# Attention values and denominators in 64x64 tiles, and ternary weights by way of int32

## What was changed

Values and denominators are now computed in 64x64 tiles, eight matmuls to a group in place of four. They go in two rounds: in the first, one half of the key rows feeds the values and the other half the denominators; in the second the halves are swapped. A later group's scores stand between the two rounds; a semaphore makes the second round wait for the first. The last two groups keep the old form.

The ternary step was a comparison with minus half the mean (a bf16 tensor) and then an instruction with two input tensors. Now the first instruction multiplies by the mean's reciprocal and writes int32 in place over the f32 unit, and the second clips that to -1 and 1 and writes fp8.

```diff
+            def weigh_half(gg, crossed, opens, closes):
+
+                hp, qd, kt = GROUPS[gg]
+                n, j = columns(gg)
+                for r in range(2):
+                    rows = slice(64 * r, 64 * r + 64)
+                    for s in range(2):
+                        cols = slice(64 * s, 64 * s + 64)
+                        if (r == 0) != crossed:
+                            mm = E.matmul(ps_o[cols, j:512], v_sb[rows, hp, kt, cols], p_sb[rows, gg % 3, s, 0:n],
+                                          start=opens, stop=closes)
+                        else:
+                            mm = E.matmul(ps_den[cols, j:512], ones_bf[rows, :], p_sb[rows, gg % 3, s, 0:n],
+                                          start=opens, stop=closes)
+                return mm
...
             for gg in range(NG + LAG):
-                if gg < NG:
-                    scores(gg)
-                if gg >= LAG:
-                    weigh_values(gg - LAG)
+                w = gg - LAG
+                if w < 0:
+                    dots(gg)
+                    biases(gg)
+                elif gg < NG:
+                    opens, closes = first_of_quarter(w), last_of_quarter(w)
+                    if opens:
+                        dots(gg)
+                        wait_weights(w)
+                        weigh_half(w, w % 2 == 1, True, False).then_inc(t_hf, 1)
+                        biases(gg)
+                    else:
+                        wait_weights(w)
+                        weigh_half(w, w % 2 == 1, False, False).then_inc(t_hf, 1)
+                        dots(gg)
+                        biases(gg)
+                    E.wait_ge(t_hf, w + 1)
+                    weigh_half(w, w % 2 == 0, False, closes).then_inc(t_pv, 1)
+                else:
+                    weigh_whole(w)
+                if w >= 0:
                     if gg - LAG in SMALL_AT:
                         for n in SMALL_AT[gg - LAG]:
                             small(n)
...
-                E.tensor_scalar(th[:, mat:mat + 1], mw[:, mat:mat + 1], 0.5, None, OP.mult)
-                E.tensor_scalar(nth[:, mat:mat + 1], mw[:, mat:mat + 1], -0.5, None, OP.mult).then_inc(v_mean, 1)
+                E.reciprocal(inv[:, mat:mat + 1], mw[:, mat:mat + 1]).then_inc(v_mean, 1)
                 E.wait_ge(v_mean, mat + 1)
...
-            def below(u):
+            def scaled(u):
                 _, mat, i = unit(u)
-                k = u - 96
                 if i == 0:
                     mean_of(mat)
                 E.wait_ge(l_ch[SLOT[u]], 16 * TURN[u])
-                if k >= 2:
-                    unit_done(E, u - 2)
-                E.tensor_scalar(c1[:, k % 2, :], held(u), nth[:, mat:mat + 1], None, OP.is_lt).then_inc(v_c1, 1)
+                E.tensor_scalar(held(u).bitcast(I32), held(u), inv[:, mat:mat + 1], None, OP.mult).then_inc(v_c1, 1)
...
-                E.scalar_tensor_tensor(dst, held(u), th[:, mat:mat + 1], c1[:, k % 2, :], OP.is_gt, OP.subtract,
-                                       saturate=False).then_inc(v_wu, 1)
+                E.tensor_scalar(dst, held(u).bitcast(I32), 1.0, -1.0, OP.min, OP.max,
+                                saturate=False).then_inc(v_wu, 1)
...
-                below(u)
+                scaled(u)
                 if u > 96:
                     ternary(u - 1)
```

More of the change, by code:

```diff
@@ L191, in build @@
         l_w2, p_w2 = sems("l_w2", 2), sem("p_w2")
+        t_hf = sem("t_hf")
         t_s, a_exp, t_pv, a_ln, a_rec, a_osb, p_o = (sem("t_s"), sem("a_exp"), sem("t_pv"), sem("a_ln"),
@@ L230, in build @@
             ("nbx", [128, NT], F32, 4), ("st6", [128, 2, 12], F32, 4), ("wacc", [128, 3, 32], F32, 4),
-            ("wsum", [128, 3], F32, 4), ("mw", [128, 3], F32, 4), ("th", [128, 3], F32, 4), ("nth", [128, 3], F32, 4),
+            ("wsum", [128, 3], F32, 4), ("mw", [128, 3], F32, 4), ("inv", [128, 3], F32, 4),
             ("mv1", [128, 2], F32, 4), ("rs1", [128, 1], F32, 4), ("mv2", [128, 2], F32, 4), ("rs2", [128, 1], F32, 4),
@@ L269, in build @@
             "id_bf", "j_bf", "ones_bf", "ones_f", "wb_sb", "wbq_sb", "neghalf", "mask_sb"))
-        (mvx, rsx, nbx, st6, wacc, wsum, mw, th, nth) = (place[n] for n in (
-            "mvx", "rsx", "nbx", "st6", "wacc", "wsum", "mw", "th", "nth"))
+        (mvx, rsx, nbx, st6, wacc, wsum, mw, inv) = (place[n] for n in (
+            "mvx", "rsx", "nbx", "st6", "wacc", "wsum", "mw", "inv"))
         (mv1, rs1, mv2, rs2, mv3, rs3, c2, sx, rsg, rsu) = (place[n] for n in (
@@ L621, in tensor_program, with dots @@
                 values(t)
-            def scores(gg):
+            def dots(gg):
                 hp, qd, kt = GROUPS[gg]
@@ L627, in scores @@
                 q0 = qd * 512 + j
-                b0 = q0 - kt * 128
                 if gg < 2:
@@ L642, in scores, with biases @@
                                  oT[64 * s:64 * s + 64, hp, q0:q0 + n], start=True, stop=False)
+            def biases(gg):
+                hp, qd, kt = GROUPS[gg]
+                n, j = columns(gg)
+                b0 = qd * 512 + j - kt * 128
                 for s in range(2):
@@ L648, in scores, with wait_weights @@
                 mm.then_inc(t_s, 1)
-            def weigh_values(gg):
+            def wait_weights(gg):
                 hp, qd, kt = GROUPS[gg]
-                n, j = columns(gg)
                 quarter = quarter_of(gg)
@@ L660, in weigh_values, with weigh_whole @@
                         E.wait_ge(a_osb, quarter)
+            def weigh_half(gg, crossed, opens, closes):
+                hp, qd, kt = GROUPS[gg]
+                n, j = columns(gg)
+                for r in range(2):
[9 more added lines that the diff above has]
+                return mm
+            def weigh_whole(gg):
+                hp, qd, kt = GROUPS[gg]
+                n, j = columns(gg)
                 first, last = kt == 0, kt == 4 * qd + 3
+                wait_weights(gg)
                 for s in range(2):
@@ L813, in below @@
                 E.wait_ge(l_ch[SLOT[u]], 16 * TURN[u])
-                if k >= 2:
-                    unit_done(E, u - 2)
-                E.tensor_scalar(c1[:, k % 2, :], held(u), nth[:, mat:mat + 1], None, OP.is_lt).then_inc(v_c1, 1)
+                E.tensor_scalar(held(u).bitcast(I32), held(u), inv[:, mat:mat + 1], None, OP.mult).then_inc(v_c1, 1)
             def ternary(u):
                 _, mat, i = unit(u)
-                k = u - 96
-                E.wait_ge(v_c1, k + 1)
+                E.wait_ge(v_c1, u - 96 + 1)
                 if mat == 0:
```

## The program it belongs to

```python
def weight_quant(w):
    scale = 1.0 / clip(mean(abs(w)), 1e-5)
    return clip(round(w * scale), -1, 1) / scale
def act_quant(x):
    scale = 127.0 / clip(max(abs(x), axis=-1), 1e-5)
    return clip(round(x * scale), -128, 127) / scale
def bitlinear(x, w): return act_quant(x) @ weight_quant(w).T

def attn(x):                                    # 16 heads of 64
    q, k, v = split(x @ W_w.T + W_b)
    s = q @ k.T / sqrt(1024) + rpb[j - i + 2047]  # causal
    o = softmax(s) @ v
    y = x + o @ proj_w.T + proj_b
    return layernorm(y) * ln_g + ln_b
def ffn(x):                                     # 1024 -> 4096 -> 1024
    return bitlinear(silu(bitlinear(x, w_gate)) * bitlinear(x, w_up), w_down)

x = x + layernorm(attn(layernorm(x)))
x = x + layernorm(ffn(layernorm(x)))
```

## Where the time went without the edit

| stretch, us | what runs | TensorE | VectorE | ScalarE | DMA share | GB/s |
|---|---|---|---|---|---|---|
| 150 to 200 | attention; sums of weights | 48.71 | 31.31 | 41.71 | 1.00 | 314 |
| 250 to 300 | attention; ternary from 263 | 48.76 | 44.94 | 40.43 | 0.86 | 249 |
| 300 to 350 | attention; ternary | 48.80 | 41.19 | 42.20 | 0.70 | 205 |
| 400 to 450 | attention; ternary | 48.84 | 31.98 | 40.78 | 0.86 | 228 |
| 500 to 540 | attention's end; chain of tile 0 | 37.94 | 27.32 | 32.62 | 0.83 | 266 |
| 540 to 575 | change to the feed-forward part | 25.21 | 29.76 | 12.99 | 0.38 | 113 |
| 605 to 1290 | feed-forward part | 671.44 | 404.47 | 188.71 | 0.58 | 146 |

### One profiled run, no edit

One profiled execution on the slowest core, in us unless ns is written; L12 is line 12 of the kernel. 1 busy time (PEld: TensorE's weight loads), 2 busy tenths in 40 slices (PEclk: granted clock), 3 DMA queues, 4 the chain that ended last, 5 costly groups with the idle time before them and its releaser, 6 DMA issues.

```text
span 1296.3 us, 23969 instructions; the slowest of 8 cores (1285.5 to 1296.3 us)
## 1 busy us (share of the span) xinstructions
PE 1217.2 (94%) x7997; PEld 498.4 (38%) x8070; DVE 806.5 (62%) x1141; ACT 603.7 (47%) x775; POOL 238.7 (18%) x354
## 2 busy tenths in 40 slices
PE   1999999999999999979999999999999999999994
PEld 0443333333323333234444444444444444444442
DVE  3565557699675766775576557557756665665532
ACT  1373888888788888813313331331233133223312
POOL 4331010111112111211112202221221122022001
PEclk9999999999999999989999999999999999999998
DMA  9999999977788888532565575556556564755555
GB/s 200 275 305 186 308 303 337 282 236 211 214 242 200 253 246 277 185 114 65 139 159 126 141 184 130 139 138 171 129 143 167 142 142 123 186 132 146 131 141 152
DMA packets 202968, 243.15 MB, mean 188 GB/s; under 512 B 92496, under 2 KB 166352, under 8 KB 202848
## 3 DMA queue, kind: packets, MB, share of 16 engines
q1 hardware_dynamic: 196272, 222.41, 60.8%
q0 software_dynamic: 5520, 14.99, 7.2%
q10 hardware_dynamic: 1056, 4.19, 1.0%
HBM read 212.38 MB, written 16.91 MB: 177 GB/s over the span
## 4 chain that ended last, share of the span: by engine, by line
PE 53%; DMA 27%; DVE 12%; issue 5%; ACT 1%; SPq 1%; POOL 1%; DVEq 0%; POOLq 0%; ACTq 0%
PE ps_g L707 15%; PE ps_u L710 15%; PE ps_dn L739 15%; DMA chunk<-wuT 9%; DMA chunk<-wdT 8%; DMA x_sb<-x 4%; PE ps_pj L675 3%; DVE stage L831 3%; DMA chunk<-wgT 3%; PE ps_v L591 2%; DVE wg_sb L831 2%; DMA chunk_more<-wuT 2%; PE ps_sm L607 1%; DVE wacc L800 1%; ACT gu_i L1171 1%
## 5 line engine op out<-in xcount | busy, mean ns | idle before, releaser
L1117 ACT ACTIVATE p_sb<-ps_s 128x1024 bf16<-128x1024 f32 (+1 forms) x320 | 280.0, 901 | 48.6 <-PE ps_s L645 38.6
L707 PE MATMUL ps_g<-wg_sb,xq_fm 128*128 128x512 fp8e4 x1024 | 243.6, 381 | 11.9 <-DMA xq_fm<-xq_tm 8.5
L710 PE MATMUL ps_u<-wu_sb,xq_fm 128*128 128x512 fp8e4 x1024 | 242.4, 380 | 0.0
L1165 ACT ACTIVATE g_act<-ps_g,rsg 128x512 bf16<-128x512 f32 x128 | 87.1, 682 | 299.3 <-PE ps_u L710 296.7
L739 PE MATMUL ps_dn<-wd_sb,gq_fm 128*128 128x512 fp8e4 x960 | 221.9, 379 | 1.0 <-ACT ob L1182 1.0
L926 DVE TENSOR_TENSOR gu<-g_act,ps_u 128x512 f32<-128x512 bf16 x128 | 87.5, 684 | 205.9 <-ACT g_act L1165 205.8
L707 PEld LDWEIGHTS ps_g<-wg_sb,xq_fm 128*128 128x128 bf16 x1024 | 99.7, 98 | 135.4 <-issue 18.5
L710 PEld LDWEIGHTS ps_u<-wu_sb,xq_fm 128*128 128x128 bf16 x1024 | 100.4, 98 | 121.5 <-issue 1.1
L739 PEld LDWEIGHTS ps_dn<-wd_sb,gq_fm 128*128 128x128 bf16 x960 | 93.9, 98 | 114.5 <-issue 1.5
L640 PE MATMUL ps_s<-oT,k_sb 64*64 64x512 bf16 (+3 forms) x1280 | 121.1, 367 | 5.4 <-DVE v_sb L786 1.8
L663 PE MATMUL ps_o<-p_sb,v_sb 128*64 128x512 bf16 (+3 forms) x640 | 119.8, 371 | 1.4 <-ACT osb L1124 1.3
(11 more groups left out here) (128 smaller groups left out, 1208.6 us busy)
## 6 DMA issues: line engine op xcount, KB each, us to landing
wd_sb<-wd_q SPq DMA_DIRECT2D x126, 512.0 KB, 4.5
chunk<-wuT SPq DMA_DIRECT2D x44, 512.0 KB, 6.1
chunk<-wdT SPq DMA_DIRECT2D x40, 512.0 KB, 6.0
chunk<-wgT SPq DMA_DIRECT2D x32, 512.0 KB, 10.5
chunk_more<-wdT SPq DMA_DIRECT2D x24, 512.0 KB, 19.0
chunk_more<-wuT SPq DMA_DIRECT2D x20, 512.0 KB, 21.1
x_sb<-x SPq DMA_DIRECT2D x16, 512.0 KB, 12.7
chunk_q<-wgT SPq DMA_DIRECT2D x16, 512.0 KB, 14.2
```

What stands on the lines that cost most here:

```text
L707: E.matmul(ps_g[k % 2][:], xq_fm[:, t % 2, kc, :], wg_sb[:, kc, k * 512:(k + 1) * 512], start=(kc == 0), stop=(kc == 7))
L710: mm = E.matmul(ps_u[k % 2][:], xq_fm[:, t % 2, kc, :], wu_sb[:, kc, k * 512:(k + 1) * 512], start=(kc == 0), stop=(kc == 7))
L1117: E.activation(p_sb[:, gg % 3, :, 0:n], ps_s[gg % 2][:, :, 0:n], AF.Exp, scale=1.0).then_inc(a_exp, 1)
L1165: E.activation(g_act[:, k % 2, :], ps_g[k % 2][:], AF.Silu, scale=rsg[:, t:t + 1]).then_inc(a_silu, 1)
```

## Measured

Run time went up by 1.1%.

The changed kernel took 1310.49 us, median of 11 runs, against 1292.52 us for the kernel before in 11 runs beside it. The ratio is 1.0114, 95% interval 1.0091 to 1.0137: some 1.1% slower, where 1275 us was forecast. The profiled execution took 1310.5 us on its slowest core, core 5.

A forecast was written before the change was run, and what follows sets the result against it. The prediction took the weights' stream on VectorE to bound the end: 31 us saved (19 + 12), of which busy DMA queues keep about a third, leaving 19 us, so 1294 - 19 = 1275 us, range 1262 to 1290.

The forecast's parts named there:

- one tile shape frees up to 0.25 us per group: TensorE, attention: one shape for all removes two changes of tile shape, freeing up to 0.25 us in each of 320 groups.
- I expect 25 to 40 us of the attention stage: Attention: expected gain of 25 to 40 us from the common tile shape, with ScalarE not allowing all of it.
- ScalarE's 1.03 us as the pace of a full group: ScalarE, attention: a full group's exponential takes 1.03 us, leaving only 0.08 us to gain in plain groups.
- So the end follows the weights, as long as TensorE gains at least the gain less 10 us: Start of feed-forward: chain starts when unit 188 lands, 524.6 us; TensorE begins first projection at 514.5 us; weights set the end.
- the new weight step is 0.6 us cheaper: VectorE, ternary step: the new instruction pair takes 1.6 us in place of 0.84 + 1.35 us, 0.6 us off a unit.
- some 31 us before what the DMA queues keep: VectorE, weights: 19 us from the first 32 units plus 12 us from the next 60, before the queues' share.
- the third taken off for the queues: Weight loads: busy DMA queues keep about a third of the 31 us, as load waits don't shrink.
- the first 32 units: VectorE, weights: these units follow VectorE directly, so the cheaper step saves 19 us.
- the next 60: VectorE, weights: these units go in rounds of load, first and second instruction; 20 times 0.6 is 12 us.
- 19 us in all: Whole kernel: expected total gain of 19 us, 1294 - 19 = 1275 us, with the feed-forward part unchanged.
- the forecast of three units to a round: VectorE, weights: the next 60 units go some three to a round, so 0.6 us is saved 20 times.
- The way to the other side that the prediction named: VectorE: int32 or fp8 instructions at 1.3 us each, weights end 21 us later, 1315 us; slower by over 1%: 0.06.

## Looking back

### Why the prediction was wrong

**The main cause.** The change makes attention longer, by 16 us (from the copy of the first quarter's output to that of the last: median of the cores 424.2 us before, 440.1 us after), and attention's end is what the feed-forward part waits for. Most of the 16 us are stops in TensorE's instruction stream and the slow clock behind them. Eight matmuls in place of four for values and denominators make 16 to a group instead of 12. While the weight loads fill the DMA queues (share 0.8 to 1.0), TensorE then stops some ten times on a core, for up to 3.6 us at a time, in the middle of a round and with no semaphore to wait for. The stops longer than 0.45 us alone add up to 5.0 to 12.5 us on a core; after the 3.56 us stop on core 5 the granted clock was 0.63 for 8 us.

Two runs show the two conditions. With the old tiles and order and only each of these matmuls cut in two, the stops came too, and the time went from 1291.3 to 1303.1 us. With the new attention and the old ternary step, weight loads of an eighth of their size (DMA share 0.30) took the stops away, and the same piece of attention went from 435.4 to 426.8 us. The changed kernel itself, with its faster weight stream, wasn't run with light loads; its 440.1 us are 13.3 us above the 426.8.

The stops are late instruction fetches. All 53 stops of more than 0.45 us on the eight cores end 1.2 to 1.7 us after a 16 KiB packet of the instruction queue q8 has landed, while such packets come only every 9 us. With TensorE's instructions the same, a packet lands, by the median of a core, 44 to 62 of these instructions later with whole weight loads than with light ones, though it takes no longer once it has started. What it waits for before that isn't shown; the weight packets on the same DMA engines are the likely cause. The Trainium skill, Runtime: NRT & Kernel Launch, section "Instruction fetch mechanics", has the sequencer fetch blocks of 16 KiB through its own DMA queue while it works through the block before; the packet size agrees. The same section calls the fetch hidden because instructions are dispatched more slowly than they are loaded. The kernel before nearly agrees, with two stops of more than 0.45 us on eight cores, and the changed one, with 53, doesn't; the measurement decides.

**That one tile shape frees up to 0.25 us per group was right, as far as TensorE goes.** Where it had nothing to wait for, four rounds took 0.87 us instead of 1.11. The Trainium skill, TensorEngine Tiling (Array Packing), section "Key Properties", says that a change of tiling mode drains the engine; the trace of before agrees, with 0.31 to 0.32 us from one kind of tile to the other and 0.24 us within a kind.

**"I expect 25 to 40 us of the attention stage" is the step that failed: it was a loss of 16 us.** The prediction took ScalarE's 1.03 us as the pace of a full group. By that, 0.08 us in each of 224 full groups gives 18 us; for the rest up to 40 it gave no sum. It put the new order of the matmuls and their greater number at nothing. But the change also moved the first round ahead of the next scores, so these stand 0.21 us later behind the exponential that releases both. From the end of one exponential there are 0.17 us to TensorE's start, 0.43 us to the start of the biases, 0.41 us to their end and 0.16 us to the next exponential, which takes 0.99 us: 2.16 us in one loop for two groups. The trace shows 2.17 to 2.21 us, against 2.22 before. With nothing but light loads to keep the stops out, the new form needed 426.8 us where the old one needs 424.2. With the scores put first and a fourth buffer for the exponential's output it needed 403.8 us, and a full group 0.98 us. So some 20 us of gain exist; the order of the rounds, perhaps with the number of buffers, hid them.

**"So the end follows the weights, as long as TensorE gains at least the gain less 10 us" failed with it, and was wrong for most cores of before already.** It was read from core 4, the slowest, where the first feed-forward matmul came at 556.5 us, 7.7 us behind attention's last one, because its input came late. That was so on three of the eight cores (by 1.7, 4.6 and 7.7 us); on the other five the feed-forward part starts within half a microsecond of attention's end (core 5: 549.2 us, with its input quantized at 541.9 us). There the weights' gain was lost, and every microsecond of attention went straight into the time. The weights' change alone, with the old attention, brought 0.2% (1291.3 us).

**That the new weight step is 0.6 us cheaper, and brings some 31 us before what the DMA queues keep, was right; the third taken off for the queues was not.** The pair of instructions went from 2.19 to 1.51 us. From unit 96 to unit 188 VectorE needed 248 us before and 217 us after, by the median of the cores: 31 us less, of which 15 came in the first 32 units (19 forecast) and 16 in the next 60 (12 forecast). So the two terms missed by about 4 us each in opposite directions, and nothing more was kept, where 19 us in all was expected. A saving of 0.68 us on each of the 92 units would be 63 us; the loads kept about half, which the forecast of three units to a round had taken in. None of this reached the end, which attention held.

**The way to the other side that the prediction named wasn't this one.** It feared that the int32 or fp8 instructions would take 1.3 us each; they take 0.77 and 0.74 us. It took TensorE's gain as certain on both sides, and gave a kernel slower by over 1% 6 in 100.

### What to carry to other kernels

Splitting an engine's work into more and shorter instructions isn't free even where each is hidden: look at how full the DMA queues are, at waits that end with no releaser in the middle of a round, and at when the packets of the instruction queue land. Before you count a freed gap as gain, follow the loop between the two engines, from the end of one's instruction through the handovers and back, in the new order; work that doesn't feed the partner belongs behind the work that does, with one more buffer if the partner needs it. And ask of every core, not of the slowest alone, what it waits for at the stage's end.

### What the runs showed of the hardware

- TensorE's stream of 64x64 matmuls and weight loads paused for up to 3.9 us at a time under a DMA share of 0.8 to 1.0, and hardly at all at 0.30, or at 0.7 to 1.0 with 12 matmuls to a group instead of 16. Each pause of more than 0.45 us in the changed kernel ended 1.2 to 1.7 us after a 16 KiB packet of instructions had landed.
- A pause of 3.56 us was followed by 8 us at a mean granted clock of 0.63; eight 512-column matmuls after it took 3.60 us instead of 1.89.
- A tensor_scalar of 128x1024 from f32 to int32, in place, takes 0.75 us, and one with two operations from int32 to fp8 0.69 us (where nothing delays them; 0.77 and 0.74 on the mean). VectorE: DVE Perf Modes in the Trainium skill, section "Mode 2×_2P — use both read ports for one tensor", allows two results per cycle for a single source from SBUF even at four bytes, and the trace agrees: 1024 columns in 0.69 us is more than one per cycle at the 0.96 GHz that the page states.
